# A wait for landed scatters in the middle of each piece of a routed feed-forward kernel

## The edit

In each piece with four blocks, GpSimd now waits, after it has issued the four scatters of blocks 0 and 1, until these four have landed (each adds 16 to the piece's semaphore), and then issues the four scatters of blocks 2 and 3. Pieces 0 and 1 have two blocks and stay as they are. Nothing else is changed.

```diff
                 pool.wait_ge(a_gate, TOPK * (p + 1))
                 pool.wait_ge(a_slot, p + 1)
                 for r in range(PIECES[p]):
+
+                    if r == 2:
+                        pool.wait_ge(s_spread[p], 16 * TOPK * r)
                     for k in range(TOPK):
                         n = r * TOPK + k
                         pool.indirect_dma_start(
```

## The computation

```python
# conditional layer, tokens of sequence b
h = gelu(x @ fc1_w.T + fc1_b)                               # 128 -> 512
shared = h @ fc2_w.T + fc2_b                                # 512 -> 96
expert_x = h @ experts_w[indices[b]].T + experts_b[indices[b]]   # 512 -> 32
y = concatenate([shared, expert_x])
# routed layer
scores = y @ router_w.T                                     # 8 experts
top_v, top_i = top_k(scores, 2)
routing_w = softmax(top_v)
for e in range(8):
    w_e = sum(where(top_i == e, routing_w, 0))
    out += gelu(y @ expert_w1[e].T) @ expert_w2[e].T * w_e
return x + out
```

## The kernel as it stood

| | |
|---|---|
| time, median of 3 runs | 271.57 us (269.55 to 271.87) |
| profiled execution | 270.65 us, span 268.6 us |
| mean granted TensorE clock | 0.91 |
| PE (TensorE matmul) busy | 214.7 us, 80% of the span |
| POOL (GpSimd) busy | 163.3 us, 61% |
| DVE / ACT busy | 147.2 us, 55% / 142.8 us, 53% |
| scatters into `slots` (L421) | 64, 68.1 us busy, mean 1064 ns |
| scatters into `results` (L432) | 78, 89.2 us busy, mean 1143 ns |

### One profiled run, no edit

The page is one execution under the profiler, slowest core; times in us unless marked ns, Lnnn a source line. Parts: engine busy times, 40 slices in busy tenths (PEclk is TensorE's granted clock), DMA queues, the critical chain, the costliest instruction groups (busy, mean ns, idle before and its releaser), DMA issues.

```text
span 268.6 us, 4312 instructions
## 1 busy us (share of the span) xinstructions
PE 214.7 (80%) x1162; PEld 178.0 (66%) x1162; DVE 147.2 (55%) x473; ACT 142.8 (53%) x240; POOL 163.3 (61%) x173
## 2 busy tenths in 40 slices
PE   8899999999706799897996899999999999930000
PEld 2878888998506677685784788888888888720000
DVE  2675566759501749879965366676776311100393
ACT  3576577556502166576675388887788344510000
POOL 6225557778777073788775378588788774665000
PEclk9999999999975779999999799999999999995555
DMA  5556636655313295866979966767554565100897
GB/s 157 181 154 199 190 103 173 188 161 126 134 51 103 88 340 212 286 227 248 362 217 388 367 238 239 256 248 253 190 185 147 178 224 166 43 4 0 289 359 290
DMA packets 29163, 53.46 MB, mean 199 GB/s; under 512 B 5290, under 2 KB 11698, under 8 KB 29140
## 3 DMA queue, kind: packets, MB, share of 16 engines
q1 hardware_dynamic: 24240, 44.65, 49.8%
q0 software_dynamic: 4544, 8.54, 9.1%
q10 hardware_dynamic: 356, 0.01, 0.1%
HBM read 24.29 MB, written 13.02 MB: 139 GB/s over the span
## 4 chain that ended last, share of the span: by engine, by line
POOL 27%; issue 22%; DMA 21%; PE 13%; DVE 9%; ACT 3%; SPq 2%; ACTq 1%; POOLq 1%; DVEq 0%
POOL results L432 17%; DMA results<-rows,back_row 12%; POOL slots L421 11%; PE dd L858 4%; DMA z<-results 4%; PE hp L840 3%; DMA picked<-slots 2%; PE hp L911 2%; SPq L369 1%; DVE hs L733 1%; PE tr L873 1%; DMA w<-ffn 1%; PE dd L848 1%; DMA slots<-y_rows,slot 1%; ACT hs L511 1%
## 5 line engine op out<-in xcount | busy, mean ns | idle before, releaser
L432 POOL DMA_INDIRECT results<-rows,back_row x78 | 89.2, 1143 | 37.3 <-issue 20.6
L421 POOL DMA_INDIRECT slots<-y_rows,slot x64 | 68.1, 1064 | 44.4 <-issue 17.7
L505 ACT ACTIVATE hs_raw<-hp 128x1024 f32<-128x1024 f32 (+1 forms) x46 | 41.2, 897 | 38.0 <-PE hp L911 29.5
L911 PE MATMUL hp<-xs,w 128*128 128x512 f32 x192 | 50.7, 400 | 5.0 <-DVE xs L725 2.4
L928 PE MATMUL dd<-hs,w 128*128 128x512 f32 x192 | 51.7, 405 | 0.0
L911 PEld LDWEIGHTS hp<-xs,w 128*128 128x128 f32 x192 | 36.1, 191 | 13.8 <-DVE xs L725 3.5
L733 DVE TENSOR_TENSOR hs<-hs_raw,hs 128x1024 fp32r<-128x1024 f32 x32 | 39.0, 1219 | 6.1 <-ACT hs L511 4.8
L928 PEld LDWEIGHTS dd<-hs,w 128*128 128x128 f32 x192 | 35.7, 193 | 6.7
L858 PEld LDWEIGHTS dd<-cond,hs_raw 128*128 128x128 f32 x256 | 32.9, 205 | 3.4 <-issue 2.1
L858 PE MATMUL dd<-cond,hs_raw 128*128 128x128 f32 x256 | 34.5, 291 | 0.0
L511 ACT ACTIVATE hs<-hs_raw 128x1024 fp32r<-128x1024 f32 x32 | 33.9, 1060 | 0.5
(11 more groups left out here) (127 smaller groups left out, 241.9 us busy)
## 6 DMA issues: line engine op xcount, KB each, us to landing
w<-ffn SPq DMA_DIRECT2D x32, 512.0 KB, 3.8
picked<-slots SPq DMA_DIRECT2D x16, 264.0 KB, 2.8
z<-results SPq DMA_DIRECT2D x8, 512.0 KB, 7.2
cond<-in_cexpT SPq DMA_DIRECT2D x32, 64.0 KB, 2.0
ffn_raw<-in_w1T SPq DMA_DIRECT2D x8, 256.0 KB, 3.5
ffn_raw<-in_w2T SPq DMA_DIRECT2D x8, 256.0 KB, 4.1
x_rows<-in_x SPq DMA_DIRECT2D x1, 2048.0 KB, 11.6
out<-z SPq DMA_DIRECT2D x8, 256.0 KB, 6.1
```

Source lines behind the costliest of these rows:

```text
L421: pool.indirect_dma_start(out=slots, out_offset=bass.IndirectOffsetOnAxis(ap=slot[:, p, n:n + 1], axis=0), in_=y_rows[:, p % YB, k, r, :], ...
L432: pool.indirect_dma_start(out=results, out_offset=bass.IndirectOffsetOnAxis(ap=back_row[:, t, r:r + 1], axis=0), in_=rows[:, t % RB, r, :] ...
L505: act.activation(by_block(hs_raw[:, (NP + t) % 2, 1, g, :], width), by_block(hp[:, g, :], width), ACT.Gelu).then_inc(c_gelu, 1)
L911: mm = pe.matmul(to, w1[:, t % WB, w, cols], xs[:, x, v, 0:width], start=m == 0, stop=m == 2)
```

## Timing with the edit

The kernel now needs 3.8% more time.

| | before | after |
|---|---|---|
| median | 271.24 us (10 runs, 269.55 to 274.59) | 282.82 us (10 runs, 279.21 to 285.33) |
| profiled execution, span | 268.6 us | 277.4 us (the execution took 279.48 us) |
| POOL idle ahead of the scatters into `slots` | 44.4 us | 55.3 us |
| matmul of tile 0 starts | 83.18 us | 92.05 us |

After / before is 1.0381, 95% interval 1.0331 to 1.0431: slower by about 10.3 us. The profiled execution is one of the quicker ones of after, 8.8 us longer than that of before, so its trace shows a little less than the whole loss.

The account below looks back on a forecast made before the run. The prediction took GpSimd's back-to-back scatters to pace the routing stage, with TensorE full behind it: 271.6 + 7.5 (pieces 2 to 5) + 1.5 (pieces 7 and 8) = 280.6, less a little: 280 us, range 276 to 284.5.

Parts of the forecast that it names:

- No slack ahead of the first pick: Routing stage: GpSimd issues scatters back to back, so the four waits of pieces 2 to 5 delay the first pick 7.5 us.
- The price of one wait: Each wait in a piece of four: 2.29 + 0.85 - 1.27 = 1.9 us, or 1.6 if the restart is nearer 0.5.
- Piece 6 hidden: The wait inside piece 6 goes into GpSimd's 6.14 us wait for slot numbers from DVE before piece 7.
- piece 8 was given a small price: One wait in the last piece, with that of piece 7 adding about 1.5 us to second pick and result scatters' start.
- Piece 7: One wait ahead of the second pick, counted with that of piece 8 at about 1.5 us for the two.
- TensorE can't win it back: Behind the routing delays TensorE is busy 20.00 of 20 us at full granted clock, so it can't recover the delay.
- The rival to the forecast: Waits cost 1.0 us each; thinner DMA traffic and stalls behind tile 0 return 4 us: about 271 us; within 1%: 0.04.

## Looking back

### Why the prediction was right, with one term too small and one right by luck

The prediction was 280 us, 276 to 284.5, slower; the kernel took 282.8 us as the median, and by the ratio about 10.3 us more than before.

**The main cause.** The kernel with the change is slower because GpSimd, which paces the routing stage, now stands idle once in each piece of four until its fourth scatter has landed, and the picks (the loads of a tile's slots) that TensorE needs wait for the last scatter of a piece. With the wait in pieces 2 to 5 alone the kernel lost 2.5% (interval 1.9 to 3.1), about 6.8 of the 10.3 us. With the same seven waits aimed at the piece before, whose scatters have landed by then, it took 270.06 us against 270.3: the wait as an instruction is free, the time until the landing is the cost. The rest of the loss comes with the waits of pieces 6 to 8, which alone cost about 4.3 us.

**No slack ahead of the first pick: right.** The prediction read the unbroken run of scatters, one each 1.27 us from 35 to 87 us, as a backlog in which each wait moves all that follows, as far as the first pick. With waits in pieces 2 and 3 alone, the last of them 32 us ahead of the pick, tile 0 still came 5.0 us late and the kernel lost 1.4%.

**The price of one wait: near in sum, wrong in both parts.** The prediction took 2.29 us for the landing and 0.85 us for the restart, 3.14 us from the fourth scatter to the fifth, which is 1.9 us over the pitch (the 1.27 us between two scatters issued back to back). Its lower price, 1.6 us with a restart of 0.5, should read 1.5. The restart takes 0.26 us: in piece 2 the fourth scatter starts at 39.27 us, lands 3.67 us later, at 42.94, and the fifth starts at 43.20. The 0.85 us had been read at a wait with a second semaphore instruction behind it; no run tests whether that instruction makes the difference. The landing of 2.29 us had been read where little else moves (DMA share 0.24 from 72 to 83 us). From the fourth scatter to the fifth the changed kernel takes 3.93, 3.58, 4.10 and 2.56 us in pieces 2 to 5, on average 3.54. Before, the same four distances added up to 5.35 us, so they grew by 8.8 us, and the last scatter of piece 5 started 8.8 us later. The two errors nearly cancelled, which is luck: 7.5 us were predicted for the four, tile 0 came 8.9 us late in the profiled execution and 7.4 us late in the one with only these four waits, and the time lost with them was 6.8 us.

The Trainium skill, in "DMA: Bandwidth & Descriptors", section "Anatomy of one DMA — SWDGE (gpsimd) path", puts a fixed 2.0 us plus bytes / 436e3 on such a transfer, most of it the receipt for the last write. For the 67,584 bytes of one scatter that is 2.16 us as an estimate; the traces' shortest landings, 2.3 us, agree, and the landings of 3.7 to 5.9 us that GpSimd waited for beside other loads lie well above it.

**Piece 6 hidden: right; piece 8 was given a small price and had none.** Piece 6's wait went into GpSimd's 6.14 us of idle time ahead of piece 7. Piece 8's was counted as a small part of 1.5 us and cost nothing. With the waits in these two alone the kernel took 270.11 us against 269.91 (ratio 0.9973 to 1.0035).

**Piece 7: mis-sized.** The prediction gave 1.5 us to pieces 7 and 8 together. The step from waits in pieces 2 to 5 (1.025) to the full change (1.0381) is 1.3%, about 3.6 us, and the waits of 6 to 8 alone cost 1.6%, about 4.3 us, of which those of 6 and 8 are nothing. Before, the last scatter of piece 7 started at 102.77 us and SyncE's wait for its landing ended at 105.45 us; then SyncE still waited 0.5 us for the second list of tiles, until 106.0. Its waits in the trace before, from 98 to 107 us:

```profile
SPq L302 <- DMA slots<-y_rows,slot: 5.6, 1, 5.6
SPq L345 <- DVEq L680: 0.5, 1, 0.5
```

So a delay of 1.9 us would have cost 1.4 us. But the fourth scatter of that piece goes out while the slots of tile 2 and the weights of tiles 1 and 2 are being loaded, and took 5.39 us to land in the run with the waits of 6 to 8. Tile 3 came 5.0 us late there. In the profiled execution of the full change that landing took 3.70 us, and tile 3 was as late as tile 0 (8.9 us each); with the waits of pieces 2 to 5 alone it was 6.7 us late behind a tile 0 that was 7.4 us late. There the wait of piece 7 shows less than 1 us, and 1.5 us of the difference between the two traces stands already at tile 0, where both kernels have the same waits. How much of the 3.6 us is piece 7's in the full change therefore stays open.

**TensorE can't win it back: right for most of the loss.** It is busy 20.00 of 20 us in each stretch from 160 to 240 us. Ahead of that there is one place that gives: in the run with the waits of 6 to 8, tile 3 was 5.0 us late but the last tile only 2.7 us, as TensorE's wait for tile 8 shrank from 3.24 to 1.26 us and the first products behind it took 1.64 us instead of 2.67. In the full change that wait did not shrink (3.65 us), and tile 9 and the last tile were 10.5 us late; the last result scatter started 10.0 us late and the end came 8.8 us late, so reading the results back gave 1.2 us back.

**The rival to the forecast, a landing price of 1.0 us given back by thinner traffic, did not happen.** In the trace of the change no wait cost less than 1.29 us over the pitch of 1.27, and those of pieces 2, 3, 4 and 7, beside other loads, cost 2.3 to 2.8 us.

Left open: why the executions of the changed kernel spread from 279.2 to 285.3 us, and why the kernel with the wait in piece 7 alone took no longer than before in some executions (three of 13 between 268.4 and 270.9 us), while with its neighbours it lost 1.6%. A landing that depends on what else is in flight would do it, but one trace for each kernel does not show it.

### What to carry to other kernels

Before a wait is put into a run of DMAs, ask two things of the trace: is the issuing engine backlogged there (only issue time between its DMAs), and does a list, a load or a product wait for the last of the run? If both, each wait costs the landing plus the restart less the pitch, however far ahead of the reader it stands (32 us here), and it has to bring in more than that. Take the landing from a stretch with the same traffic, not from the quietest row: here 2.3 us quiet and 3.7 to 5.9 us beside loads.

### What the hardware showed beyond that

- Landing under load. Two windows of the DMA view, 78 to 82 us of the changed kernel (no other issue in it) and 96 to 106 us of the run with the waits of pieces 6 to 8 (issues: count, KB each, median us to landing):

```profile
slots<-y_rows,slot POOLq DMA_INDIRECT x3, 2.3
```

```profile
w<-ffn SPq DMA_DIRECT2D x3, 512.0 KB, 5.2
...
slots<-y_rows,slot POOLq DMA_INDIRECT x5, 4.0
```

 The scatters are the same size in both, 128 rows of 528 bytes or 66 KB. Beside three loads of 512 KB their median is 4.0 us, and the one that GpSimd waited for took 5.39.

- The granted clock gave some of the loss back and took some more. After 10.04 us idle, before the change, piece 8's 24 products took 4.49 us; after 18.99 us idle, with the change, 2.92 us, as the granted clock rose to its upper level (2.4 GHz of 1.2 and 2.4) earlier in the work behind the gap: tile 0 started at 83.18 us and the clock was 0.50 until 90 us before; tile 0 started at 92.05 us and the clock was 0.50 until 95 us with the change. So piece 7's first scatter was only 7.0 us late behind a tile 0 that was 8.9 us late. At tile 8 it went the other way: the first six `hp` products after the gap took 2.31 us where they had taken 1.54, the granted clock of 160 to 180 us is 0.91 instead of 1.00, and tile 9 was 10.5 us late behind a tile 8 that was 9.3 us late. The Trainium skill, in "TensorE: Matmul & The Clock Gate", section "What's actually happening", says that an idle array goes to the 1.2 GHz level; the traces agree on both gaps (granted clock 0.50 in the first microseconds of work behind each), and the size of the loss behind them varied from gap to gap.
